# Softmax maxima and attention outputs turned by DMA, and maximum units handed out by the size of the exponential step

## The edit

- The first pass no longer has four units in each slot. A running account gives every slot units in proportion to the size of its exponential step (`tensor_share`, `vector_share`), so that the units of a layer end 22 slots before its last step, in layer 0 too.
- Maxima: VectorE writes them into the packed queries `qtok` (now two buffers), and a second DMA transpose of that chunk brings queries and maxima into `qT`. TensorE's turn, ScalarE's copy and four small DMAs go.
- Outputs: GpSimd splits the float32 outputs into 16-bit halves, one DMA transpose turns them, GpSimd joins the halves, VectorE takes the reciprocal, GpSimd multiplies. These run 1 to 8 slots after the chunk's last step. TensorE's float32 transposes and VectorE's multiply go.
- `misc` becomes a plain third score bank; unit u uses bank u % 3.
- The value operand has 9 columns a head instead of 32. GpSimd's packing and head norms are cut into parts with a slot each; the transposes of a group's operands go to slots 36 to 39 of the group two before it.

```diff
-LEAD0, LEAD1 = 40, 22
+LEAD0, LEAD1, TAIL = 40, 22, 22
+SPLIT_IN, MERGE_IN, RECIP_IN, SCALE_IN, REST = 1, 4, 7, 8, 9
...
+def vector_share(u):
+    g, s, h = unit(u)
+    t, kc = COMBOS[s]
+    return (0.60 if kc < t // 4 else 0.15 + P * (t % 4 + 1) / 960) + 0.19 * (s in CHUNK_END)
+
+def tensor_share(s):
+    c, j = STEPS[s]
+    return 0.3 + 1.5 * (1 - max(0, j - 4 * c) / 4)
...
-    return [(seq[i - lead] if i >= lead else None, seq[i] if i < len(seq) else None)
-            for i in range(len(seq) + lead)] + [(None, None)] * 3
+    u0 = HG * NSTEP * first
+    slots = [(None, range(u0 + HG * i, u0 + HG * i + HG)) for i in range(lead)]
+    at, end = u0 + HG * lead, u0 + HG * len(seq)
+    rate = sum(map(vector_share, range(at, end))) / sum(tensor_share(s) for _, s in seq[:len(seq) - TAIL])
+    owed = 0.0
+    for i, (g, s) in enumerate(seq):
+        owed += rate * tensor_share(s)
+        lo = at
+        while at < end and (owed >= vector_share(at) / 2 or i == len(seq) - TAIL):
+            owed -= vector_share(at)
+            at += 1
+        slots.append(((g, s), range(lo, at)))
+    return slots + [(None, range(0))] * REST
...
+        def out_turn(sp, g, c):
+            sp.wait_ge(split_done, 4 * g + c + 1)
+            need(sp, merge_done, 4 * g + c)
+            sp.dma_start_transpose(turned_o.rearrange("p (n k) -> p n k", k=P), halved).then_inc(o_turned, 16)
 
         def max_to(sp, g, c):
-            sp.wait_ge(mT_read, 4 * g + c + 1)
-            for h in range(HG):
-                row = 64 * (h % 2) + MROW
-                sp.dma_start(qT[g % 2][row:row + 2, 4 * c:4 * c + 4, h // 2, :],
-                             mT[c % 2][2 * h:2 * h + 2, :].rearrange("e (t k) -> e t k", k=P))\
-                  .then_inc(m_loaded[c], 16)
+            sp.wait_ge(negm_ready, 4 * g + c + 1)
+            sp.dma_start_transpose(qT[g % 2][:, 4 * c:4 * c + 4, :, :].rearrange("p t a k -> p (t a) k"),
+                                   qtok[g % 2][:, 4 * c:4 * c + 4, :, :].rearrange("p t h r -> p (t h r)"))\
+              .then_inc(m_loaded[c], 16)
...
+        def out_split(pool, g, c):
+            k = 4 * g + c
+            pool.wait_ge(o_read, k + 1)
+            need(pool, o_turned, 16 * k)
+            pool.tensor_copy(halved.rearrange("p (e q) -> p e q", e=2),
+                             oT[c % 2].bitcast(U16).rearrange("p (q e) -> p e q", e=2)).then_inc(split_done, 1)
+
+        def out_merge(pool, g, c):
+            k = 4 * g + c
+            pool.wait_ge(o_turned, 16 * (k + 1))
+            need(pool, y_done, k - 3)
+            pool.tensor_copy(whole[c].rearrange("p n d -> p (n d)").bitcast(U16).rearrange(
+                                 "p (n d e) -> p n d e", d=D + 1, e=2),
+                             turned_o.rearrange("p (e n d) -> p n d e", e=2, d=32)[:, :, 0:D + 1, :])\
+                .then_inc(merge_done, 1)
...
-            def turn_max(g, c):
-                take_misc(pe, (mT_read, 4 * g + c + 1))
...
-            def turn_out(g, c):
-                take_misc(pe, (y_done, 4 * g + c + 1))
...
-                if UNIT_BANK[u] == SPARE:
-                    take_misc(pe, (max_done, u + 1))
-                else:
-                    need(pe, max_done, UNIT_BEFORE[u] + 1)
-                o = sq_ring[UNIT_BANK[u]]
+                need(pe, max_done, u - 2)
+                o = sq[u % 3]
...
-                    m = pe.matmul(oacc[32 * h:32 * h + 32, off:512], vpad[gpar][:, j, h, :],
+                    m = pe.matmul(oacc[32 * h:32 * h + D + 1, off:512], vpad[gpar][:, j, h, :],
...
             for i in range(lo, hi):
-                S, M = SLOTS[i]
+                S, us = SLOTS[i]
                 ahead = SLOTS[i + 1][0] if i + 1 < NSLOT else None
-                if M:
-                    scores(*M, 0)
+                parts = split_units(us)
+                for u in parts[0]:
+                    scores(u)
                 for a_ in range(2):
                     if ahead:
                         scores_t(*ahead, a_)
-                    if M:
-                        scores(*M, 1 + a_)
+                    for u in parts[1 + a_]:
+                        scores(u)
                 if S:
                     weigh(*S)
-                if M:
-                    scores(*M, 3)
-                if i in MAX_AT:
-                    turn_max(*MAX_AT[i])
-                if i - 2 in OUT_AT:
-                    turn_out(*OUT_AT[i - 2])
+                for u in parts[3]:
+                    scores(u)
...
+            def recip_out(g, c):
+                k = 4 * g + c
+                dve.wait_ge(merge_done, k + 1)
+                need(dve, y_done, k - 3)
+                dve.reciprocal(rec[:, c, :], whole[c][:, :, D]).then_inc(recip_done, 1)
```

More of the change, by code:

```diff
@@ L25 @@
 I32 = mybir.dt.int32
+U16 = mybir.dt.uint16
 ALU = mybir.AluOpType
@@ L72 @@
 S_AT = {w: i for i, (w, _) in enumerate(SLOTS) if w}
-M_AT = {w: i for i, (_, w) in enumerate(SLOTS) if w}
+U_AT = {u: i for i, (_, us) in enumerate(SLOTS) for u in us}
 ENDS = [(g, c) for g in range(3 * GL) for c in range(NCH)]
-MAX_AT = {M_AT[g, CHUNK_END[c]] + 1: (g, c) for g, c in ENDS}
-OUT_AT = {S_AT[g, CHUNK_END[c]]: (g, c) for g, c in ENDS}
-TURN_AT = {S_AT[g - 2, CHUNK_START[-1] + 4 * c + 3]: (g, c) for g, c in ENDS if g in (2, 3) or g >= GL + 2}
-TURN_AT.update({L1_AT + 10 + c: (GL + 1, c) for c in range(NCH)})
[L81 to L91, removed]
+LAST_UNIT = {(g, c): HG * (NSTEP * g + CHUNK_END[c]) + HG - 1 for g, c in ENDS}
+MAX_AT = {U_AT[LAST_UNIT[w]] + 1: w for w in ENDS}
+assert len(MAX_AT) == len(ENDS)
+assert all(U_AT[LAST_UNIT[g, c]] + 4 <= S_AT[g, CHUNK_START[c]] for g, c in ENDS)
+assert all(U_AT[HG * NSTEP * g] > S_AT[g - 2, NSTEP - 1] + 4 for g in (*range(2, GL), *range(GL + 2, 3 * GL)))
+OUT_AT = {S_AT[g, CHUNK_END[c]]: (g, c) for g, c in ENDS}
+TURN_AT = {S_AT[g - 2, NSTEP - 4 + c]: (g, c)
+           for g, c in ENDS if g in (2, 3) or g >= GL + 2}
+PACK_AT = {S_AT[g - 2, 22 + 2 * n]: (g, "KQ"[n // 3], n % 3)
+           for g in (*range(2, GL), *range(GL + 2, 3 * GL)) for n in range(6)}
+V_AT = {S_AT[g - 1, 2]: g for g in (*range(1, GL), *range(GL + 1, 3 * GL))}
+TURN_AT.update({L1_AT + 10 + c: (GL + 1, c) for c in range(NCH)})
 WINDOWS = {(1, "gather"): (0, 8), (2, "scatter"): (8, 16), (2, "gather"): (16, 24),
@@ L101 @@
             **{L1_AT + 7 + n: [("qkv1", 2 * n), ("qkv1", 2 * n + 1)] for n in range(NT // 2)}}
-PROJECT_AT = {**{M_AT[3 * GL - 1, NSTEP - 1] + 2 + n: ("yTa", n) for n in range(4)},
-              **{M_AT[3 * GL - 1, NSTEP - 1] + 8 + n: ("proja", n) for n in range(4)}}
-NORM_AT = {S_AT[GL + n, 14]: n for n in range(2)}
+PROJECT_AT = {**{U_AT[LAST_UNIT[3 * GL - 1, NCH - 1]] + 2 + n: ("yTa", n) for n in range(4)},
+              **{U_AT[LAST_UNIT[3 * GL - 1, NCH - 1]] + 8 + n: ("proja", n) for n in range(4)}}
+NORM_PARTS = 7
+HEADS_AT = {S_AT[GL + n, 4 + 2 * k]: (n, k) for n in range(2) for k in range(NORM_PARTS)}
+HEADS_AT.update({S_AT[GL + n, 24 + 2 * k]: (n, NORM_PARTS + k) for n in range(2) for k in range(2)})
+NORM_AT = {S_AT[GL + n, 19]: n for n in range(2)}
 NORM_TILES = (1, 4, 6, 10, 13)
@@ L122, in const_at, with split_units @@
     return out, at
+def split_units(us):
+    n = [(len(us) + 3 - k) // 4 for k in (2, 1, 3, 0)]
+    return [us[sum(n[:k]):sum(n[:k + 1])] for k in range(4)]
 def need(eng, sem, value):
@@ L216, in build @@
         rest = part(NT * HG * D).rearrange("p (t h d) -> p t h d", h=HG, d=D)
-        mT = [part(256).bitcast(BF16) for _ in range(2)]
+        qtok.append(packed())
         assert at[0] <= EXPERTS_AT
@@ L220, in build @@
         kT.append(q_operand())
-        vpad = [part(NT * HG * 32).rearrange("p (t h d) -> p t h d", h=HG, d=32) for _ in range(2)]
+        vpad = [part(NT * HG * (D + 1)).rearrange("p (t h d) -> p t h d", h=HG, d=D + 1) for _ in range(2)]
         mqa_rows = big[:, at[0]:at[0] + NT * (C + 2 * D)].rearrange("p (t c) -> p t c", t=NT)
@@ L226, in build @@
         oT = [part(512) for _ in range(2)]
+        halved = part(512).bitcast(U16)
+        turned_o = part(512).bitcast(U16)
+        whole = [part(4 * HG * (D + 1)).rearrange("p (n d) -> p n d", d=D + 1) for _ in range(NCH)]
         assert at[0] <= 25600
@@ L264, in build @@
         oacc = ps("oacc", [P, 512])
-        sq = [ps("sq0", [P, 512]), ps("sq1", [P, 512])]
-        misc = ps("misc", [P, 512])
-        sq_ring = sq + [misc]
+        sq = [ps(f"sq{i}", [P, 512]) for i in range(3)]
         banks = [st[0][:, 0, :], st[0][:, 1, :], st[1][:, 0, :], st[1][:, 1, :]]
@@ L349, in turn @@
         def turn(sp, g, c):
-            for dst, src in ((kT, ktok), (qT, qtok)):
+            for dst, src in ((kT, ktok), (qT, qtok[g % 2])):
                 sp.dma_start_transpose(dst[g % 2][:, 4 * c:4 * c + 4, :, :].rearrange("p t a k -> p (t a) k"),
@@ L444, in _, with pack_part @@
             sp.wait_ge(out_done, 16)
[L447 to L454, removed]
+        def pack_part(eng, steps, g, which, i):
```

(130 more changed lines are left out.)

82 lines of the change are left out of this document (18 added, 64 removed).

## What the kernel has to compute

```python
scores = einsum('bhtd,bhsd->bhts', q, k) / sqrt(D)     # D = 8, 16 heads, T = 2048
scores = where(causal, scores, -inf)
att = softmax(scores, axis=-1)
y = einsum('bhts,bhsd->bhtd', att, v)
# around it: _layernorm, rms norms of q and k, projections, routed experts
```

## The kernel as it stood

| what | value |
|---|---|
| time, median of 3 runs | 1979.68 us (1976.29 to 1982.07) |
| the profiled execution | 1988.24 us, span 1986.4 us |
| TensorE busy | 1664.4 us (84%) |
| VectorE busy | 1382.8 us (70%) |
| ScalarE busy | 1082.6 us (54%) |
| GpSimd busy | 293.4 us (15%) |
| chain of waits that ended last | TensorE 62%, VectorE 23%, issue 5%, GpSimd 4%, ScalarE 3%, DMA 2% |

### One profiled run, no edit

One profiled execution on the slowest core, in us unless ns is written; L12 is line 12 of the kernel. 1 busy time (PEld: TensorE's weight loads), 2 busy tenths in 40 slices (PEclk: granted clock), 3 DMA queues, 4 the chain that ended last, 5 costly groups with the idle time before them and its releaser, 6 DMA issues.

```text
span 1986.4 us, 34821 instructions
## 1 busy us (share of the span) xinstructions
PE 1664.4 (84%) x12756; PEld 773.9 (39%) x12756; DVE 1382.8 (70%) x3656; ACT 1082.6 (54%) x1493; POOL 293.4 (15%) x330
## 2 busy tenths in 40 slices
PE   5762967868789999987488988999999999999798
PEld 3762934837522323222222232323232323233455
DVE  4534446364589898921679897989898989895322
ACT  2321411313257676787326766676767676777552
POOL 2134033043320200000211214202020200000000
PEclk9875966958889999999579998999999999999899
DMA  7221231212401011000220100101010201001000
GB/s 275 58 54 35 64 73 49 61 28 60 97 3 29 17 23 23 1 2 1 43 43 1 34 12 12 33 12 33 12 33 12 34 12 34 2 1 37 1 0 22
DMA packets 144582, 68.29 MB, mean 34 GB/s; under 512 B 107568, under 2 KB 140336, under 8 KB 143008
## 3 DMA queue, kind: packets, MB, share of 16 engines
q1 hardware_dynamic: 139808, 55.64, 12.1%
q0 software_dynamic: 4608, 10.43, 1.8%
HBM read 25.09 MB, written 15.40 MB: 20 GB/s over the span
## 4 chain that ended last, share of the span: by engine, by line
PE 62%; DVE 23%; issue 5%; POOL 4%; ACT 3%; DMA 2%; DVEq 0%; POOLq 0%; ACTq 0%
PE oacc L640 18%; PE sq L625 13%; DVE mpart L1077 12%; PE st L848 6%; PE sq L858 5%; PE st L599 4%; PE misc L625 4%; PE st L754 3%; POOL xs_dram L499 3%; DVE consts L1073 3%; ACT xT L927 2%; DVE masked L1073 2%; PE sq L764 1%; POOL xn L507 1%; PE misc L586 1%
## 5 line engine op out<-in xcount | busy, mean ns | idle before, releaser
L927 ACT ACTIVATE big<-st 128x1024 f32<-128x1024 f32 x480 | 430.7, 897 | 314.9 <-PE st L606 165.1
L625 PE MATMUL sq<-big 64*128 64x512 bf16 (+3 forms) x1422 | 501.5, 379 | 119.4 <-DVE mpart L1077 54.0
L1077 DVE TENSOR_REDUCE mpart<-sq 128x1 f32<-128x512 f32 x870 | 561.5, 684 | 47.0 <-PE sq L625 28.1
L640 PE MATMUL oacc<-big 128*32 128x512 f32 (+3 forms) x1920 | 449.2, 547 | 8.1 <-issue 7.1
L640 PE MATMUL oacc<-xT,big 128*32 128x512 f32 (+3 forms) x1920 | 449.2, 547 | 0.0
L927 ACT ACTIVATE xT<-st 128x1024 f32<-128x1024 f32 x480 | 429.2, 894 | 3.1 <-PE st L606 3.1
L599 PE MATMUL st<-big 64*128 64x512 bf16 (+3 forms) x1920 | 394.7, 355 | 18.3 <-ACT xT L927 11.5
L625 PEld LDWEIGHTS sq<-big 64*128 64x128 bf16 x1422 | 125.1, 94 | 577.6 <-DVE mpart L1077 361.6
L1073 DVE CUSTOM_DVE_ANT_0 consts<-sq,mask_row 128x256 bf16<-128x256 f32 (+3 forms) x552 | 256.0, 492 | 74.8 <-PE sq L625 66.1
L1077 DVE TENSOR_REDUCE mpart<-misc 128x1 f32<-128x512 f32 x282 | 192.8, 684 | 11.4 <-PE sq L625 11.3
L625 PE MATMUL misc<-big 64*128 64x512 bf16 (+3 forms) x498 | 186.2, 374 | 12.4 <-DVE mpart L1073 3.0
(11 more groups left out here) (200 smaller groups left out, 1724.5 us busy)
## 6 DMA issues: line engine op xcount, KB each, us to landing
big<-in_w SPq DMA_DIRECT2D x8, 1024.0 KB, 14.0
y<-xs_dram SPq DMA_DIRECT2D x28, 256.0 KB, 3.1
ys_dram<-big SPq DMA_DIRECT2D x28, 256.0 KB, 2.4
big<-big SPq DMA_DIRECT2D x192, 2.0 KB
xs_dram<-big POOLq DMA_DIRECT2D x1, 1984.0 KB, 13.6
big<-in_moe_w SPq DMA_DIRECT2D x1, 1728.0 KB, 7.0
big<-big SPq DMA_TRANSPOSE x96, 3.2
x<-in_x SPq DMA_DIRECT2D x1, 1024.0 KB, 5.4
```

The source lines that it names most:

```text
L625: pe.matmul(o[:, 0:n], qT[gpar][rows, t, h // 2, :], kT[gpar][rows, 4 * kc:4 * kc + n // P, h // 2, :], start=True, stop=True).then_inc(sq ...
L640: m = pe.matmul(oacc[32 * h:32 * h + 32, off:512], vpad[gpar][:, j, h, :], probs[s % 2][h // 2][:, h % 2, off:512], start=(j == 0), stop=( ...
L927: act.activation(probs[s % 2][a_][:, :, off:512], st[a_][:, :, off:512], ACT.Exp)\
L1077: dve.tensor_reduce(m, unit[:, 0:n], AX.X, ALU.max).then_inc(max_done, 1)
```

## Measured

Run time went down by 4.7%.

| what | value |
|---|---|
| time, median | 1887.92 us (1884.71 to 1889.12, 4 runs) |
| time of the kernel before, beside it | 1980.5 us |
| ratio after to before | 0.9533, 95% interval 0.9513 to 0.9553 |
| the profiled execution, span | 1882.9 us |
| TensorE, VectorE, ScalarE, GpSimd busy | 1577.3, 1345.5, 1058.8, 384.3 us |

What follows compares the result with a forecast made beforehand. The prediction took TensorE and VectorE to bind jointly in mixed attention work. It summed 1979.7 - 32 (turns) - 13 (layer 0 pacing) - 8 (layer 1 slots) + 9 (output chain) = 1936 us, 1895 to 1982 us 8 times in 10.

Steps and rivals of the forecast that it cites:

- the longer output chain: After each layer's last chunk: split, transpose, merge, reciprocal and scale are exposed, about 4.5 us more each, 9 us added.
- the term of 32 us: Mixed stretches: removing TensorE's turns frees 1.05 us a chunk, 46 us for roughly 44 chunks; 32 counted as both engines bind.
- the multiply that the forecast counted: VectorE in mixed stretches: it loses only the 0.29 us multiply per chunk, 13 us in all.
- The wait that the forecast named: VectorE before the narrowest masked maxima: a third score bank never lent out should shorten waits such as 18.9 us.
- GpSimd's added operations as hidden: Per chunk: three added GpSimd operations, listed with two more DMA transposes at 3.2 us each, hidden behind the lead.
- Pacing: Layer 0: 18 of 40 tail steps move under the maxima, 13 of 31 us kept; layer 1: evener slots, perhaps 8 us.
- Both engines bind: Where both kinds of attention work run together, TensorE and VectorE bind jointly, busy 46.9 and 47.5 of 50 us.
- The way to a slower kernel: GpSimd and SyncE queue: late slot-order work holds back VectorE's reciprocal and maxima, about 2010 us; chance of slower 0.13.

## Looking back

### Why the time fell by twice what was forecast

**The main cause: the turns of maxima and outputs on TensorE, with the score bank that they borrowed. Taking them away was worth 57 us, and the forecast counted 23.** With four units in each slot as before the change (even slots) and neither turn the kernel takes 1909.5 us, with both turns put back 1965.2 us: 0.0290 of the time before. The outputs' turn alone is 34 us, the maxima's 20 us. These 57 us are what is left after the longer output chain, which comes with the outputs' way over DMA and for which the forecast added 9 us; so they answer to its 32 - 9 = 23 us.

**The step that failed: the term of 32 us, TensorE's busy time taken as the price of the turns.** The forecast took TensorE's busy time of the turns, 46 us, and discounted it to 32 because VectorE binds as well. A dummy load of the same eight transposes a chunk, put into the kernel after the change, cost only 16 us, so the transposes are the smaller part. (That kernel has proportional slots, while the turns were put back with even slots; the dummy load with even slots was not measured.) Waiting in TensorE's queue for the finished maxima, added to the dummy load, changed nothing that can be told apart (1901.8 against 1906.5 us, intervals overlap). What the real turns have beyond both is the hand-over of the bank: in and behind their slots scores have two banks instead of three, VectorE or ScalarE must empty the bank, and VectorE multiplies the outputs by their reciprocals. In the last five groups of layer 1 (the steady groups, 504.5 us long before the change) both turns cost 27.5 us. TensorE was busy 13.6 us more and idle 13.9 us more, and all of its added idle time lies right at the turns (24.2 us of idle time there against 8.9 without them, 9.3 against 10.8 us elsewhere); VectorE was busy 12.2 us more, of which 5.8 us is the multiply that the forecast counted. The granted clock was 0.99 with and without the turns there. The wait that the forecast named, before the narrowest maxima, hardly moved: 18.9 us for 105 of them before, 16.8 us for 116 after. How the rest divides between bank count, ScalarE's copy and four small DMAs was not separated.

**A term the forecast did not have: GpSimd's work in parts, and the start of layer 0.** It counted GpSimd's added operations as hidden and gave nothing for cutting the old ones into parts. With even slots and both turns back the kernel is still 17 us (0.0085) below the kernel before; GpSimd's parts, the later transposes of operands and the 9-column values are then all that is left of the change. Putting GpSimd's head norms and packing back into blocks, with all else as after the change, costs 17 us as well. The two are not the same collisions, so the equal size is not a proof. The blocks cost 14.2 us in layer 1's first two and a half groups, 3.6 us in the steady groups and nothing in layer 0. But half of what the kernel before takes more than the one with even slots and both turns lies in layer 0, where it took 308.9 against 297.3 us until its last maxima, 11.6 us; layer 1's first groups differ by 9.7 us, the steady ones by 1.4 us. So the blocks of that run can answer for the half in layer 1 only. The mechanism there is in the trace of the kernel before, where VectorE's copy of 128x16 numbers takes 2.79 us instead of 0.18 us while GpSimd multiplies 128x2048:

```profile
1198.51 0.22 DVE L1037 TENSOR_REDUCE negm<-mpart 128x16 f32<-128x64 f32 x1
1198.76 2.79 DVE L1040 CAST mtok<-negm 128x16 bf16<-128x16 f32 x1
```
```profile
1197.77 3.75 POOL L543 TENSOR_TENSOR big<-big,ss 128x2048 f32<-128x2048 f32 x1 [42.78 <-DVE ss L1084]
```
```profile
1203.07 0.61 PE L625 MATMUL sq<-big 64*128 64x512 bf16 x1 [2.87 <-DVE mpart L1073]
```

TensorE stood 2.87 us behind it, and its clock was 0.50 in the next 6.8 us (1202.7 to 1209.5). In layer 1's first two and a half groups nine such copies took 9.6 us, against 1.6 us with even slots and both turns kept but GpSimd's work in parts; that stretch was 270.1 and 260.4 us. After the change they took 2.2 us. Together with the subtraction behind each it is 12.2, 5.4 and 6.3 us. The Trainium skill, "SBUF — State Buffer", section "SBUF: two separate sides", says that VectorE's second port pair is GpSimd's only one and that whoever starts first holds it for a whole instruction, against VectorE operations in a mode that uses both port pairs, or with two SBUF inputs while GpSimd reads SBUF. The trace agrees: the copy ends at 1201.55 us with GpSimd's multiply at 1201.52, and with blocks put back a copy and the two-input subtraction behind it end with GpSimd's two multiplies (1048.18 with 1048.12, 1052.77 with 1052.69 us), while the reduction of 0.22 us beside them is not stretched.

Of the half in layer 0, 6.2 us lie at the start. VectorE gets back to its maxima 10.3 us behind the first exponential step in the kernel before, and 4.1 us behind it with even slots and both turns. GpSimd's packing runs from 547.2 us beside VectorE's work there; in the other kernel it begins 11 us behind the first step. TensorE ran 43 matrix multiplications at a clock of 0.50 in the first 13.7 us, and 102 at 0.83 in the other kernel. Four VectorE operations take 2.48 us before (0.87 us in the other kernel), and narrower values make needless the clearing of the value operands' 23 unused columns, twice 1.28 us:

```profile
549.11 2.48 DVE L1291 TENSOR_SCALAR xn<-xn,wtop 128x128 f32<-128x128 f32 x4
551.97 1.28 DVE L1297 MEMSET big<- 128x1472 f32 x1 [0.37 <-DVE xn L1291]
```

No run puts these back alone, so what each is worth stays open, and so do the other 5 us.

**Pacing: right in layer 0, right in size alone in layer 1.** The forecast had 13 us in layer 0 for moving 18 steps under the maxima and 8 us in layer 1 for evener slots, 21 us. Even slots cost 18 us by ratio; by the windows layer 0 is 349.5 us with even slots and 339.0 us with proportional ones, 10.5 us, and layer 1 up to its last maxima 721.4 and 711.3 us, 10.1 us. The reason was right for layer 0: its tail loses 33.0 us and the filled part gives back 22.5 us. In layer 1 the size was met by luck: 8.2 of the 10.1 us lie in the first two and a half groups, where the clock was 0.96 with even slots and 0.99 with the others, and only 1.9 us in the five steady groups. Whether evener slots kept the clock up was not shown.

**The longer output chain: right, a little smaller than forecast.** 9 us were forecast, 4.5 at each layer's end. From layer 0's last output to layer 1's first maximum it went from 49.7 to 54.5 us, and the end behind the last output from 132.6 to 134.5 us, 6.7 us together. With even slots, where only the turns differ, from layer 0's last output to layer 1's first step is 113.2 us against 107.6 with both turns back, and the end 134.3 against 132.6 us: 7.3 us. Mid-layer it is hidden: the transposes still land in 3.2 us with twice as many of them.

**Both engines bind: right, and more so after.** TensorE and VectorE are busy 93.7% and 93.9% of the steady groups, after 93.3% and 90.3% before.

**The way to a slower kernel did not happen.** It was that GpSimd and SyncE, which work in slot order, come late and hold back VectorE's reciprocal. From 1030 to 1730 us GpSimd's last multiply waits for VectorE's reciprocal (212.4 us in 29 chunks), and VectorE has no idle time before its reciprocals.

**Altogether** the three parts measured are 57 us for the turns, 18 us for the pacing and 17 us for the rest, 92 us; the forecast had 23, 21 and nothing.

### What to carry to other kernels

Where two engines share the bottleneck through a ring of banks, do not price a side job that borrows a bank by its own busy time: here transposes of the same size alone cost 16 us, and the turns with the hand-over of the bank 57 us. Put the whole job back to price it, and look for the idle time that it leaves on both engines right beside it. Look for small instructions whose longest duration is many times their median; a block on GpSimd beside them is a suspect, and it can be cut or moved. Put a load back without its hand-over too, since the two had very different prices here.

### What was unexpected about the hardware

- A GpSimd multiply of 128x2048 float32 numbers held up VectorE operations on 16 numbers a partition: 2.79 us for 0.18, and with blocks put back 4.56 us for 0.23. VectorE's reductions out of PSUM kept their mean, 684 ns before and 681 ns after.
- One standstill of 6.07 us on TensorE brought its clock from 2.4 to 1.2 GHz (1.00 to 0.50) for 6.8 us; the kernel before had eight falls to half clock inside its mixed stretches, of 3.4 or 6.8 us each and 37 us in all, and the kernel after none from 556 to 886 us and from 1000 to 1753 us.
- A 2-byte DMA transpose of 128x1024 elements stayed at 3.2 us from issue to landing when their number went from 96 to 192.
